# A two-layer recurrent block on one core: the complex scan moved to GpSimd, the last sum to VectorE, TensorE's products spread one to a place

## The chip, the cores and the metric

One core of one Trainium2 chip runs the whole program. Its engines are TensorE (PE; its weight loads are shown as PEld), VectorE (DVE), ScalarE (ACT), GpSimd (POOL) and SyncE (SP), which here issues transfers. The metric is the device time of one execution in microseconds (us).

## The reference, cut to what matters

The input is x of 16 sequences, 128 time steps and 128 features, with one condition vector for each sequence. Two layers follow. Layer 0 is attention and a quantised feed-forward block. Layer 1, which the change concerns, is a pipeline of recurrences:

```python
# 1. a plain recurrence over time on x + the condition
next_h = tanh(xw_t + prev_h @ Wh)
# 2. a diagonal complex recurrence with 64 states, on the h of 1
a = complex(a2[...,0], a2[...,1]) * (rsqrt(a_mag2) * sigmoid(log(a_mag2)))
s_t = a_t * (s_{t-1} + u_t)            # written there as an associative scan
x = x + real(V @ s + xc) @ w_out.T
# 3. a gated recurrence (GRU) on that x
Z = sigmoid(xz + H @ Whz.T + bhz); R = sigmoid(xr + H @ Whr.T + bhr)
H_new = Z*H + (1-Z) * tanh(xh + (R*H) @ Whh.T + bhh);  Y = H_new @ Whq.T + bhq
# 4. a small net for each of 64 units with 8 pairs of inner neurons, on Y
h = relu(s[..., None]*W1 + b1); g = sum_h(h*W2) + b2; x = x + g @ Wout + bout
```

## The kernel before

Features lie on the 128 partitions, and time and sequence on the free axis. Time is cut into 16 chunks (`NCH`) of 8 steps (`CT`) with 16 sequences each (`B`). After the attention stage, all engines walk through 21 *ticks*, k = 0 to 20, each of 8 *steps*, j = 0 to 7. In tick k the plain recurrence (`rnn`) works on chunk k, the preparation of the complex scan (`front`) on chunk k-1, the scan and its output (`scan`) on chunk k-2, the GRU (`gru`) on chunk k-3, the output product of the GRU (`y_`) on chunk k-4 and the last net (`ffn`) on pairs of chunks after that: odd ticks (`par` 1) begin a pair, even ones (`par` 0) end it. So the GRU runs in ticks 3 to 18, in 128 steps one after the other, and everything else is laid between its instructions by hand: every engine runs its list in order, and what is written into step j runs there.

A GRU step goes TensorE (`four` on gate r: L613, L614, L616, L617) → ScalarE `g_r` (L865) → VectorE `rh_hi`, `rh`, `rh_lo` (L1291, L1292, L1304) → TensorE `four` on the candidate → ScalarE tanh into `add` (L885) → VectorE `hg_hi`, `hg`, `hg_lo` (L1351, L1353, L1355) → the next step. Products are float16 in two parts, high and low, 16 columns wide. TensorE has two places in a step for other work: place A after the plain recurrence's `four` and ahead of the candidate's, and place B behind the candidate's. VectorE has two as well: slot 0 between `add` (L1306) and `r_lo` (L1312), and slot 1 behind `hg_lo`.

The scan of a chunk is 8 multiplications (`scan_mul`, L1256), 8 sums (`scan_sum`, L1264 and L1266) and a start (L1247) on VectorE, each waiting for the one before it. Its states are gathered in `s_all` (`scan_all`, L1280, and copies on ScalarE, L898), which TensorE multiplies by `g_out` (`scan_y`, L634). The factors of the scan (`a4`) come from `gate_factor` and `a_quads` (L1233 to L1242). The last net's sum over its 8 pairs of neurons is made by TensorE (`ffn_g`, L645), with diagonal weights `w2_d`. A bias of a gate is added by three products of bfloat16 parts (`bias`, L597). GpSimd works in the attention stage only: it expands keys and values (`kbd` L317, `vbd` L327) and splits weights.

Ticks 7 to 14 run in a hardware loop of two ticks a turn; the others are written out.

Of the kernel before, what the change touches and what calls it, by code (L numbers as in the profile page):

```python
# [21 lines left out]
NI = 64  # L22
# [26 lines left out]
def build(nc, d, out):  # L49

    with ExitStack() as ctx:
# [3 lines left out]
        def sem(name):  # L55
# [87 lines left out]
        ones_b = sb("ones_b", [2, 128], BF16)  # L143
# [15 lines left out]
        inv_a = sb("inv_a", [128, NI])  # L159
        fac_a = sb("fac_a", [128, NI])  # L160
# [24 lines left out]
        w2_d = sb("w2_d", [128, NK, 64])  # L185
# [3 lines left out]
        ld_c, ld_w, ld_u, ld_att, ld_ff, ld_v, ld_rec, ld_l1 = (  # L189
            sem(n) for n in ("ld_c", "ld_w", "ld_u", "ld_att", "ld_ff", "ld_v", "ld_rec", "ld_l1"))  # L190
# [24 lines left out]
        (y_pe, y_cp, i_mm, i_cp, q_re, q_mm, q_x, w2_set, o_mm, g_mm, g_cp, stored) = (sem(n) for n in (  # L215
            "y_pe", "y_cp", "i_mm", "i_cp", "q_re", "q_mm", "q_x", "w2_set", "o_mm", "g_mm", "g_cp", "stored"))
# [4 lines left out]
        def _(sp):  # L221
# [45 lines left out]
            sp.wait_ge(stored, 16 * (NCH // 2))  # L267

        W_LOADS, U_LOADS, ATT_LOADS, FF_LOADS, V_LOADS, L1_LOADS = 16 * 1, 16 * 2, 16 * 5, 16 * 3, 16 * 2, 16 * 18

        @block.gpsimd
        def _(pool):
# [6 lines left out]
            pool.memset(s_end[:, :, :], 0.0).then_inc(zeros_set, 1)  # L279
            pool.memset(s_all[:, :, :, :], 0.0).then_inc(zeros_set, 1)  # L280
# [50 lines left out]
            def attention(c, par, front, back, ahead, ahead2):  # L331
# [6 lines left out]
                if 6 <= c < 8:  # L338
                    inner_weights(c - 6)
# [7 lines left out]
        ZEROS = 8  # L347
# [11 lines left out]
        FFN_AT = ({1: (2, 3), 2: (4, 5), 3: (6, 7)}, {5: (0,), 6: (1,)})  # L359
        RELU_AT = ({0: (6,), 1: (7,)}, {4: (0,), 5: (1, 2), 6: (3, 4), 7: (5,)})  # L360
# [8 lines left out]
        def _(pe):  # L369
# [224 lines left out]
            def bias(ps, w, first):

                for part in range(3):
                    pe.matmul(ps, b_s[:, part, w, :], ones_b[:, :], start=(first and part == 0), stop=False,  # L597
                              skip_group_check=True)
# [6 lines left out]
            def gate_x(w, par, c):  # L605

                pe.matmul(gate(w, par), w_gx[:, w, :], x_all[:, bass.ds(c * CH, CH)], start=False,  # L607
                          stop=False, skip_group_check=True)
# [22 lines left out]
            def scan_y(parts):  # L631

                for w in parts:
                    mm = pe.matmul(bank[6][:, 0:CH], g_out[:, w, :], s_all[:, w, :, :], start=(w == 0), stop=(w == 2))  # L634
                if 2 in parts:
                    mm.then_inc(y_mm, 1)

            def ffn_g(pair, kks):


                if kks:
                    pe.wait_ge(q_re, NK * pair + kks[-1] + 1)
                for kk in kks:
                    half = 64 * (kk % 2)
                    mm = pe.matmul(bank[7][half:half + 64, 0:2 * CH], w2_d[:, kk, :], relu[:, kk, :],  # L645
                                   start=(kk < 2), stop=(kk >= NK - 2))
                    if kk == NK - 1:
                        mm.then_inc(g_mm, 1)

            def tick(k, par, rnn, front, scan, gru, y_, ffn, pair):  # L650
                c1, c2, c3, c4 = k - 1, k - 2, k - 3, k - 4
                odd = 1 - par
                for j in range(CT):
# [19 lines left out]
                    if front and j == 0:  # L673
# [3 lines left out]
                        scan_ax(odd, range(4))  # L677
                    if y_ and j == 2:

                        pe.wait_ge(g_h, CT * c4 + CT)  # L680
                        pe.matmul(bank[6][:, CH * par:CH * par + CH], w_q[:, :], hg[:, par, :, :, 1],
                                  start=True, stop=True).then_inc(y_pe, 1)
                    if scan and j == 3:

                        bias(gate(0, par), 0, True)
                        bias(gate(1, par), 1, True)
# [723 lines left out]
def run_ticks(eng, tick):  # L1410
# [7 lines left out]
    for k in range(7):  # L1418
        one(k)
# [66 lines left out]
```

## Time and profile before

| | |
|---|---|
| median of 3 runs | 494.19 us (492.79 to 494.19) |
| the profiled execution's own time | 494.37 us |
| its span in the trace | 492.6 us |
| TensorE busy | 416.4 us (85%) |
| VectorE busy | 336.1 us (68%) |
| ScalarE busy | 252.0 us (51%) |
| GpSimd busy | 73.1 us (15%) |
| mean granted TensorE clock | 0.673 of full speed |

Busy shares are means over the attention stage (up to about 140 us), ticks 0 to 2 (to about 182 us) and the GRU's ticks (182 to 479 us), which have different limits. What matters is who waits for whom in each.

### The profile page before, as it was taken

To read this page: it belongs to the slowest core of one execution; us is meant where nothing else is said; L and a number is where in the kernel's file an instruction comes from. 1 tells how busy PE (TensorE), PEld (TensorE's weight loads), DVE (VectorE), ACT (ScalarE), POOL (GpSimd) and SP (SyncE) were. 2 spreads that over 40 slices of the span, in tenths; PEclk is the share of its full clock that TensorE was granted. 3 is DMA by queue.
4 is the path that set the end of the run, shared out by engine and by line. 5 is a ranking of instruction groups with operands and counts; after the bars stand their busy time and mean duration, and the time that the engine had idled before them with its cause. 6 is when DMAs were issued, how large, how long until landed. Compare 5 with 4: busy or idle time off the path is not lost.

```text
span 492.6 us, 13158 instructions
## 1 busy us (share of the span) xinstructions
PE 416.4 (85%) x4402; PEld 302.4 (61%) x4402; DVE 336.1 (68%) x1851; ACT 252.0 (51%) x1226; POOL 73.1 (15%) x53
## 2 busy tenths in 40 slices
PE   5767877788989887788998998998998998997765
PEld 4566756666534455676686676686776676675432
DVE  4536556677323768888788788788788789787441
ACT  2623432332445455557657657656656756644534
POOL 3155746765400000000000000000000000000000
PEclk9979989998899995555555555555555555555556
DMA  7311111111100000000000000000000000000000
GB/s 198 83 29 19 19 16 20 22 17 22 16 0 1 0 2 2 2 1 3 2 1 13 2 2 11 0 0 11 0 0 11 0 0 13 0 3 12 1 1 21
DMA packets 26979, 7.09 MB, mean 14 GB/s; under 512 B 21202, under 2 KB 26260, under 8 KB 26932
## 3 DMA queue, kind: packets, MB, share of 16 engines
q1 hardware_dynamic: 26356, 6.28, 5.8%
q8 instruction: 26, 0.43, 0.4%
q10 hardware_dynamic: 576, 0.21, 0.2%
q14 instruction: 21, 0.17, 0.1%
HBM read 4.38 MB, written 2.10 MB: 13 GB/s over the span
## 4 chain that ended last, share of the span: by engine, by line
PE 52%; DVE 33%; ACT 5%; issue 4%; SPq 4%; DMA 1%; POOL 0%; DVEq 0%; POOLq 0%
PE psum L645 7%; PE psum L607 5%; PE psum L616 5%; PE psum L507 5%; PE psum L634 5%; PE psum L548 3%; PE psum L537 2%; DVE rh_hi L1291 2%; ACT g_r L865 2%; PE psum L732 2%; DVE rh_lo L1304 2%; DVE s_all L1280 2%; DVE hg_lo L1355 2%; DVE hg_hi L1351 2%; PE psum L617 2%
## 5 line engine op out<-in xcount | busy, mean ns | idle before, releaser
L865 ACT ACTIVATE g_r<-psum 128x16 f32<-128x16 f32 x128 | 23.6, 184 | 74.3 <-PE psum L617 73.1
L613 PEld LDWEIGHTS psum<-hg_hi,w_lo 128*128 128x128 f16 x254 | 27.6, 109 | 52.8 <-DVE hg_hi L1351 47.3
L613 PE MATMUL psum<-hg_hi,w_lo 128*128 128x16 f16 x254 | 43.4, 190 | 18.0 <-DVE hg_hi L1351 17.7
L645 PE MATMUL psum<-relu,w_d 128*64 128x256 f32 x128 | 43.3, 653 | 1.2 <-ACT relu L926 1.2
L885 ACT ACTIVATE add<-psum 128x16 f32<-128x16 f32 x128 | 23.7, 185 | 39.8 <-PE psum L617 37.6
L1291 DVE TENSOR_TENSOR rh_hi<-g_r,hg 128x16 f16<-128x16 f32 x127 | 22.2, 175 | 31.6 <-ACT g_r L865 29.9
L874 ACT ACTIVATE h_rnn<-psum,b_rnn 128x16 f32<-128x16 f32 x128 | 35.6, 278 | 14.3 <-PE psum L617 13.9
L616 PE MATMUL psum<-hg_lo,w_lo 128*128 128x16 f16 x254 | 36.9, 179 | 4.3
L1312 DVE TENSOR_TENSOR r_lo<-h_rnn,r_hi 128x16 f16<-128x16 f32 x128 | 22.4, 175 | 25.8 <-ACT r_hi L875 16.0
L614 PE MATMUL psum<-hg_hi,w_hi 128*128 128x16 f16 x254 | 39.5, 174 | 0.0
L317 POOL TENSOR_TENSOR kbd<-kv,kmask 128x1024 f32<-128x1024 f32 x16 | 30.8, 1926 | 46.8 <-DMA v_c<-v_dram 24.1
L875 ACT ACTIVATE r_hi<-psum,b_rnn 128x16 f16<-128x16 f32 x128 | 36.3, 283 | 0.0
L926 ACT ACTIVATE relu<-s_ff,b,w 128x256 f32<-128x256 f32 x64 | 35.9, 592 | 0.3
L617 PE MATMUL psum<-hg_lo,w_hi 128*128 128x16 f16 x254 | 35.7, 174 | 0.0
L613 PE MATMUL psum<-rh_hi,w_lo 128*128 128x16 f16 x128 | 26.2, 204 | 9.9 <-DVE rh_hi L1291 9.6
L327 POOL TENSOR_TENSOR vbd<-v_c,vmask 128x1024 f32<-128x1024 f32 x16 | 31.2, 1952 | 12.3 <-DMA v_c<-v_dram 11.3
L1048 DVE TENSOR_TENSOR attn<-psum,prec 128x128 f32<-128x128 f32 x16 | 4.7, 292 | 41.2 <-PE psum L507 41.2
L1351 DVE TENSOR_TENSOR_SCAN hg_hi<-keep,add 128x32 f16<-128x32 f32 x128 | 27.1, 212 | 8.2 <-ACT add L885 8.0
L614 PEld LDWEIGHTS psum<-hg_hi,w_hi 128*128 128x128 f16 x254 | 29.7, 117 | 4.6 <-issue 2.4
L616 PEld LDWEIGHTS psum<-hg_lo,w_lo 128*128 128x128 f16 x254 | 26.4, 104 | 8.7 <-DVE hg_lo L1355 8.2
L634 PE MATMUL psum<-s_all,g_out 128*128 128x128 f32 x96 | 30.7, 457 | 0.0
L607 PE MATMUL psum<-x_all,w_gx 128*128 128x128 f32 (+1 forms) x96 | 30.5, 456 | 0.0
(216 smaller groups left out, 1331.0 us busy)
## 6 DMA issues: line engine op xcount, KB each, us to landing
v_c<-v_dram SPq DMA_DIRECT2D x128, 8.0 KB, 1.7
v_dram<-kv SPq DMA_DIRECT2D x16, 64.0 KB, 1.6
out_t<-x_all SPq DMA_DIRECT2D x8, 128.0 KB, 1.9
x_all<-in_x SPq DMA_DIRECT2D x3, 256.0 KB, 5.6
w_ff<-in_w_ff SPq DMA_DIRECT2D x1, 512.0 KB, 7.7
w_rec<-in_w_rec SPq DMA_DIRECT2D x1, 256.0 KB, 6.2
w_qkv<-in_w_qkv SPq DMA_DIRECT2D x1, 192.0 KB, 2.6
x_all<-in_x SPq DMA_DIRECT2D x1, 192.0 KB, 3.7
```

What stands on the lines that cost most here:

```text
L607: pe.matmul(gate(w, par), w_gx[:, w, :], x_all[:, bass.ds(c * CH, CH)], start=False, stop=False, skip_group_check=True)
L613: pe.matmul(ps, w_lo[:, w, :], hi, start=False, stop=False, skip_group_check=True)
L614: pe.matmul(ps, w_hi[:, w, :], hi, start=False, stop=False, skip_group_check=True)
L616: pe.matmul(ps, w_lo[:, w, :], lo, start=False, stop=False, skip_group_check=True)
L617: pe.matmul(ps, w_hi[:, w, :], lo, start=False, stop=True, skip_group_check=True).then_inc(done, 1)
L634: mm = pe.matmul(bank[6][:, 0:CH], g_out[:, w, :], s_all[:, w, :, :], start=(w == 0), stop=(w == 2))
L645: mm = pe.matmul(bank[7][half:half + 64, 0:2 * CH], w2_d[:, kk, :], relu[:, kk, :], start=(kk < 2), stop=(kk >= NK - 2))
L865: act.activation(g_r[:, :], gate(0, odd)[:, cols], ACT.Sigmoid).then_inc(g_rs, 1)
L874: act.activation(h_rnn[:, par, j, :], ps, ACT.Tanh, bias=b_rnn[:, 0:1]).then_inc(r_h, 1)
L875: act.activation(r_hi[:, :], ps, ACT.Tanh, bias=b_rnn[:, 0:1]).then_inc(r_h16, 1)
L926: act.activation(relu[:, kk, :], s_ff[:, :], ACT.Relu, bias=b1[:, kk:kk + 1], scale=w1[:, kk:kk + 1]).then_inc(q_re, 1)
L1351: dve.tensor_tensor_scan(hg_hi[:, :, :].rearrange("p b s -> p (b s)"), keep_, add_, 0.0, ALU.mult, ALU.add).then_inc(g_h16, 1)
```

## The change

Five things change together. (1) The scan and its factors go from VectorE to GpSimd, which now walks through the ticks as well; the sum of a step is two additions instead of one reduction, so a chunk's scan has 24 instructions in a chain, and the factors have 4. (2) The states are written into `s_hist` as they arise, and TensorE reads them, and `xc`, from where they are: `s_all`, its gathering and ScalarE's copies go. As the two halves of the partitions hold different sequences, each product of `scan_y` is now two, with weights whose other half is zero, on 64 columns each. (3) The sum of the last net is made by VectorE (`inner_sum`), one instruction of 128x256 for each pair of neurons, and ScalarE's `g_s` goes. (4) A gate's bias is one product with 6 rows instead of three with 2; the 6 rows are put together by three small transfers behind the attention stage. (5) TensorE's other products, ScalarE's relu and VectorE's work are placed anew, mostly one to a place; `w_in` and `w_y` are applied in halves. Ticks 7 and 8 are written out, so that the loop covers ticks 9 to 14.

```diff
+            sp.wait_ge(split_b, 5)
+            for part in range(3):
+                sp.dma_start(b_6[2 * part:2 * part + 2, :, :], b_s[:, part, :, :]).then_inc(ld_b, 16)
...
+            def scan_start(c2):
+                pool.wait_ge(u_cp, c2 + 1)
...
+                    pool.wait_ge(y_mm, c2)
+                    pool.tensor_tensor(s_w[:, :, :], s_hist[:, :, CT - 1, :].rearrange("p c b -> p b c"),
+                                       u_first[:, :, :], ALU.add).then_inc(s_init, 1)
+                pool.wait_ge(s_init, c2 + 1)
+            def scan_step(c2, i):
+                at = slice(HB * i, HB * i + HB)
+                new = s_hist[:, :, i, :].rearrange("p c b -> p b c")
+                pool.tensor_tensor(m3[:, at, :, 0:2], a4[:, at, :].rearrange("p b (c k) -> p b c k", c=2),
+                                   bc(s_w[:, :, :], 2, 2), ALU.mult).then_inc(s_m, 1)
+                pool.wait_ge(s_m, CT * c2 + i + 1)
+                pool.tensor_tensor(new, m3[:, at, :, 0], m3[:, at, :, 1], ALU.add).then_inc(s_red, 1)
+                if i < CT - 1:
+                    pool.wait_ge(s_red, CT * c2 + i + 1)
+                    pool.tensor_tensor(s_w[:, :, :], new, m3[:, at, :, 2], ALU.add).then_inc(s_next, 1)
+                    pool.wait_ge(s_next, (CT - 1) * c2 + i + 1)
+            def scan_factors(c1):
...
+                pool.tensor_tensor(fac_a[:, :], root[:, 0, :], inv_a[:, :], ALU.mult).then_inc(a_fac, 1)
...
+            def scan_y(par, w):
+                for h in range(2):
+                    ps = bank[6][:, 0:CH].rearrange("p (t b) -> p t b", t=CT)[:, :, HB * h:HB * h + HB]
+                    state = xc[:, par, 1, 1:CT + 1, :] if w == 2 else s_hist[:, w, :, :]
+                    mm = pe.matmul(ps, g_out[:, h, w, :], state, start=(w == 2 and h == 0), stop=(w == 1),
+                                   skip_group_check=True)
...
+                    if scan and j == 3:
...
+                        scan_y(par, 2)
+                    if scan and j == 4:
+                        scan_y(par, 1)
...
+                    if scan and j == 3:
+                        pe.wait_ge(s_red, CT * c2 + CT)
+                        scan_y(par, 0)
                     if scan and j == 4:
-                        scan_y((0, 1))
...
+                        pe.wait_ge(x_1, c2 + 1)
+                        gate_x(0, par, c2)
...
+            def inner_sum(pair, kk):
+                dve.wait_ge(q_re, NK * pair + kk + 1)
...
+                    dve.scalar_tensor_tensor(g_s[:, :] if kk == NK - 1 else g_t[:, :], relu[:, kk, :],
+                                             w2[:, kk:kk + 1], g_t[:, :], ALU.mult, ALU.add).then_inc(g_acc, 1)
...
+            SUM_SLOT = {(0, 0): 0, (0, 1): 1, (1, 0): 2, (6, 1): 3, (7, 0): 4, (7, 1): 5}
```

GpSimd had nothing behind its last `vbd` of the attention stage. Now one tick on it reads as follows (the start of the scan, then per step the product `m`, the new state in `s_hist` and the next `s_w`; the last rows are the factors of the next chunk's scan):

```order
L350 TENSOR_TENSOR s_w<-s_hist,u_first 128x16 [waits y_mm,u_cp,a_a4]
L358 TENSOR_TENSOR m<-a,s_w 128x16x2 [waits s_init]
L361 TENSOR_TENSOR s_hist<-m 128x8x2 [waits s_m]
L364 TENSOR_TENSOR s_w<-s_hist,m 128x16 [waits s_red]
L358 TENSOR_TENSOR m<-a,s_w 128x16x2 [waits s_next]
...
L372 TENSOR_TENSOR fac_a<-root,inv_a 128x64 [waits a_root,a_inv,a_cp]
L374 TENSOR_TENSOR a<-ax,fac_a 128x64x2 [waits a_fac]
L376 TENSOR_TENSOR a<-ax,fac_a 128x64
L378 TENSOR_TENSOR a<-ax_neg,fac_a 128x64 [waits a_neg]
```

Each row of the scan waits for the one ahead of it, and the factors wait for VectorE and ScalarE as well.

On VectorE, step 0 of tick 6, an even one, stood thus in the kernel before, with the scan's `m` and `s_w` between the GRU's instructions:

```order
L1291 TENSOR_TENSOR rh_hi<-g_r,hg 128x16
L1292 TENSOR_TENSOR rh<-g_r,hg 128x16
L1247 TENSOR_TENSOR s_w<-s_end,u_first 128x16
L1304 TENSOR_TENSOR rh_lo<-rh,rh_hi 128x16
L1306 TENSOR_TENSOR add<-g_z,hg 128x16
L1312 TENSOR_TENSOR r_lo<-h_rnn,r_hi 128x16
L1256 TENSOR_TENSOR m<-a,s_w 128x16x2
L1264 TENSOR_REDUCE s_w<-m 128x16
L1351 SCALAR_TENSOR_TENSOR hg_hi<-keep,add 128x32
L1353 SCALAR_TENSOR_TENSOR hg<-keep,add 128x32
L1355 TENSOR_TENSOR hg_lo<-hg,hg_hi 128x16
```

In the changed kernel a step of the same tick holds the GRU's instructions and at most two slots of other work, here step 1 with a sum of the last net in slot 0 and the magnitude in slot 1:

```order
L1345 TENSOR_TENSOR rh_hi<-g_r,hg 128x16
L1346 TENSOR_TENSOR rh<-g_r,hg 128x16
L1349 TENSOR_TENSOR rh_lo<-rh,rh_hi 128x16
L1351 TENSOR_TENSOR add<-g_z,hg 128x16
L1304 SCALAR_TENSOR_TENSOR g_t<-relu,w,g_t 128x256
L1317 TENSOR_TENSOR r_lo<-h_rnn,r_hi 128x16
L1383 SCALAR_TENSOR_TENSOR hg_hi<-keep,add 128x32
L1385 SCALAR_TENSOR_TENSOR hg<-keep,add 128x32
L1387 TENSOR_TENSOR hg_lo<-hg,hg_hi 128x16
L1250 TENSOR_TENSOR mag<-ax 128x128
L1255 TENSOR_SCALAR rsq<-mag 128x128
```

What the scan had between them is gone, and the sums of 128x256 are new.

TensorE's rows around the scan's output, in tick 6 before: two products of `g_out` in place B of step 4 and one in place A of step 5.

```order
L617 MATMUL psum<-rh_lo,w_hi 128x16
L634 MATMUL psum<-s_all,g_out 128x128 x2
L613 MATMUL psum<-hg_hi,w_lo 128x16
...
L617 MATMUL psum<-r_lo,w_hi 128x16
L634 MATMUL psum<-s_all,g_out 128x128
L613 MATMUL psum<-rh_hi,w_lo 128x16
```

Now two products of 64 columns stand in place A of step 3, two in its place B, and two in place A of step 4, with `gate_x` behind them in place B:

```order
L659 MATMUL psum<-r_lo,w_hi 128x16
L678 MATMUL psum<-xc,g_out 128x8x8 x2
L655 MATMUL psum<-rh_hi,w_lo 128x16
...
L659 MATMUL psum<-rh_lo,w_hi 128x16
L678 MATMUL psum<-s_hist,g_out 128x8x8 x2
...
L678 MATMUL psum<-s_hist,g_out 128x8x8 x2
L655 MATMUL psum<-rh_hi,w_lo 128x16
...
L649 MATMUL psum<-x_all,w_gx 128x128
```

The scan's output moved one step earlier and takes six weight loads of `g_out` instead of three.

## Rows read from the trace of the kernel before

**Rows 1.** Busy shares, granted clock in 40 slices, and the GRU's stretch.
```profile
PE 416.4 (85%) x4402; PEld 302.4 (61%) x4402; DVE 336.1 (68%) x1851; ACT 252.0 (51%) x1226; POOL 73.1 (15%) x53
PEclk9979989998899995555555555555555555555556
182.00:479.00 297.00, 261.20 (x2717) 195.76 (x2717) 236.19 (x1545) 174.19 (x961) 0.00 (x0) 0.50 0.01 4
```
**Rows 2.** The chain that ended last, shares of the span by line.
```profile
PE psum L645 7%; PE psum L607 5%; PE psum L616 5%; PE psum L507 5%; PE psum L634 5%; PE psum L548 3%; PE psum L537 2%; DVE rh_hi L1291 2%; ACT g_r L865 2%; PE psum L732 2%; DVE rh_lo L1304 2%; DVE s_all L1280 2%; DVE hg_lo L1355 2%; DVE hg_hi L1351 2%; PE psum L617 2%
```
**Rows 3.** All of `g_r`; then single ones, the first with ScalarE's copy of `u` (start, duration).
```profile
L865 ACT ACTIVATE g_r<-psum x128: 163/184/186, 182.4 to 478.7; 128x16 f32<-128x16 f32 x128
...
217.98 0.32 ACT L914 ACTIVATE m<-psum 128x112 f32<-128x112 f32 x1
218.42 0.18 ACT L865 ACTIVATE g_r<-psum 128x16 f32<-128x16 f32 x1
...
222.81 0.18 ACT L865 ACTIVATE g_r<-psum 128x16 f32<-128x16 f32 x1 [0.73 <-PE psum L617]
224.90 0.18 ACT L865 ACTIVATE g_r<-psum 128x16 f32<-128x16 f32 x1 [0.38 <-PE psum L617]
...
474.39 0.18 ACT L865 ACTIVATE g_r<-psum 128x16 f32<-128x16 f32 x1 [0.60 <-PE psum L617]
476.55 0.18 ACT L865 ACTIVATE g_r<-psum 128x16 f32<-128x16 f32 x1 [0.97 <-PE psum L617]
```
**Rows 4.** The step between 222.81 and 224.90 in order of time.
```profile
222.81 0.50 PEld L681 LDWEIGHTS psum<-hg,w_q 128*128 128x128 f32 x2
223.02 0.17 DVE L1291 TENSOR_TENSOR rh_hi<-g_r,hg 128x16 f16<-128x16 f32 x1 [0.19 <-ACT g_r L865]
...
223.81 0.18 ACT L885 ACTIVATE add<-psum 128x16 f32<-128x16 f32 x1 [0.30 <-PE psum L617]
224.05 0.21 DVE L1351 TENSOR_TENSOR_SCAN hg_hi<-keep,add 128x32 f16<-128x32 f32 x1
224.41 0.17 DVE L1355 TENSOR_TENSOR hg_lo<-hg,hg_hi 128x16 f16<-128x16 f32 x1
```
**Rows 5.** Groups of TensorE: shapes, count, busy us, mean ns.
```profile
L645 PE MATMUL psum<-relu,w_d 128*64 128x256 f32 x128 | 43.3, 653 | 1.2 <-ACT relu L926 1.2
L634 PEld LDWEIGHTS psum<-s_all,g_out 128*128 128x128 f32 x96 | 22.4, 311 | 0.6 <-issue 0.5
L626 PEld LDWEIGHTS psum<-h_rnn,w_ax 128*64 128x64 f32 x256 | 15.0, 202 | 2.3 <-ACT h_rnn L874 1.5
```
**Rows 6.** Groups of VectorE.
```profile
L1256 DVE TENSOR_TENSOR m<-a,s_w 128x32 f32<-128x32 f32 x128 | 24.0, 187 | 1.3
L1304 DVE TENSOR_TENSOR rh_lo<-rh,rh_hi 128x16 f16<-128x16 f32 x128 | 22.3, 174 | 2.6
L1199 DVE SCALAR_TENSOR_TENSOR rsq_u<-rsq_t,mag 128x128 f32<-128x128 f32 x48 | 13.9, 290 | 0.5
```
**Rows 7.** GpSimd in the attention stage, in order of time.
```profile
73.49 1.93 POOL L317 TENSOR_TENSOR kbd<-kv,kmask 128x1024 f32<-128x1024 f32 x1 [4.03 <-issue]
75.50 1.96 POOL L327 TENSOR_TENSOR vbd<-v_c,vmask 128x1024 f32<-128x1024 f32 x1
77.53 1.04 POOL L295 TENSOR_TENSOR w_d<-ident,w 64x512 f32<-64x512 f32 x1
```
**Rows 8.** A small VectorE instruction while GpSimd works.
```profile
120.16 1.95 POOL L327 TENSOR_TENSOR vbd<-v_c,vmask 128x1024 f32<-128x1024 f32 x1
120.33 1.81 DVE L1119 TENSOR_TENSOR c_lo<-cond,c_hi 128x16 f16<-128x16 f32 x1
```
**Rows 9.** Tick 2's second step, and the end of the program.
```profile
170.47 0.10 PEld L616 LDWEIGHTS psum<-r_lo,w_lo 128*128 128x128 f16 x1 [1.49 <-DVE r_lo L1312]
...
487.50 0.20 PEld L645 LDWEIGHTS psum<-relu,w_d 128*64 128x64 f32 x4 [0.69 <-ACT relu L926]
488.73 0.70 PE L729 MATMUL psum<-g_s,w_y 128*128 128x256 f32 x2 [0.57 <-ACT g_s L917]
```

More of the change, by code:

```diff
@@ L348, in cond_psum, with tick @@
+            def tick(k, par, rnn, front, scan, gru, y_, ffn, pair):
+                c1, c2 = k - 1, k - 2
+                if scan:
+                    scan_start(c2)
+                    for i in range(CT):
+                        scan_step(c2, i)
+                if front:
+                    scan_factors(c1)
+            run_ticks(pool, tick)
+        ZEROS = 7
         def cond_psum(g):
@@ L590, in _, with bias @@
             pe.wait_ge(split_b, 5)
-            pe.wait_ge(w2_set, 2)
+            pe.wait_ge(ld_b, 48)
             pe.wait_ge(split_c, 2)
[L594 to L598, printed above, removed]
+            def bias(ps, w):
+                pe.matmul(ps, b_6[:, w, :], ones_b[:, :], start=False, stop=False, skip_group_check=True)
             def rnn_in(k, par):
@@ L629, in scan_ax, with inner_in, inner_out @@
                         mm.then_inc(a_mm, 1)
[L631 to L635, printed above, removed]
-                    mm.then_inc(y_mm, 1)
[L638 to L648, printed above, removed]
+            def scan_y(par, w):
[4 more added lines that the diff above has]
+                                   skip_group_check=True)
+                if w == 1:
+                    mm.then_inc(y_mm, 1)
+            def inner_in(pair, half):
+                at = slice(CH * half, CH * half + CH)
+                mm = pe.matmul(bank[7][:, 256 + CH * half:256 + CH * half + CH], w_in[:, :], y_g[:, at],
+                               start=True, stop=True)
+                if half == 1:
+                    mm.then_inc(i_mm, 1)
+            def inner_out(pair, half):
+                at = slice(CH * half, CH * half + CH)
+                if half == 0:
+                    pe.wait_ge(g_acc, NK * pair + NK)
+                mm = pe.matmul(bank[7][:, at], w_y[:, :], g_s[:, at], start=True, stop=True)
+                if half == 1:
+                    mm.then_inc(q_mm, 1)
             def tick(k, par, rnn, front, scan, gru, y_, ffn, pair):
@@ L911, in tick @@
                         act.wait_ge(u_mm, c1 + 1)
+                        if not (isinstance(c1, int) and c1 == 0):
+                            act.wait_ge(s_next, (CT - 1) * c1)
                         u = bank[4][:, 256:384].rearrange("p (c n) -> p n c", c=2)
@@ L923, in tick @@
                         act.wait_ge(i_cp, pair + 1)
-                    if ffn:
-                        for kk in RELU_AT[par].get(j, ()):
-                            act.activation(relu[:, kk, :], s_ff[:, :], ACT.Relu, bias=b1[:, kk:kk + 1],
-                                           scale=w1[:, kk:kk + 1]).then_inc(q_re, 1)
+                    if ffn and j in RELU_AT[par]:
+                        kk = RELU_AT[par][j]
+                        if not (isinstance(pair, int) and pair == 0):
+                            act.wait_ge(g_acc, NK * pair - NK + kk + 1)
+                        act.activation(relu[:, kk, :], s_ff[:, :], ACT.Relu, bias=b1[:, kk:kk + 1],
+                                       scale=w1[:, kk:kk + 1]).then_inc(q_re, 1)
             run_ticks(act, tick)
@@ L1416, in one @@
              5 <= k <= NCH + 4, (k - 5) // 2)
-    for k in range(7):
+    for k in range(9):
         one(k)
-    with eng.Fori(1, NCH // 2 - 3) as i:
+    with eng.Fori(2, NCH // 2 - 3) as i:
         tick(2 * i + 5, 1, True, True, True, True, True, True, i)
```

317 lines of the change are left out of this document (136 added, 181 removed).

## The prediction

> **What bounds the kernel now.** I read the page's busy shares first [rows 1]: TensorE is busy for 416.4 us of a span of 492.6, VectorE for 336.1, GpSimd for 73.1. Then the window of the GRU's ticks, 182 to 479 us, whose figures after the length are the busy time of TensorE, its weight loads, VectorE, ScalarE and GpSimd, then the granted clock [rows 1]. TensorE is busy for 261.2 of 297 us, GpSimd for none, and the clock is 0.50 in all of it, the lower of its two levels (1.2 GHz); the row of slices says the same. So every TensorE price below is one at 1.2 GHz. The chain that ended last [rows 2] is shared out over many small lines. What stands highest besides the attention stage and the GRU's own products is work laid between the steps: the last net's sums (L645, 7%) and the scan's output (L634, 5%).
>
> The measure for the GRU is the distance of one `g_r` from the next. The 128 of them start at 182.4 to 478.7 us, so 127 steps take 296.3 us, or 2.33 each, and a tick of eight 18.67 [rows 3]. Single steps come down to 2.09 (222.81 to 224.90), and a step of the last tick, in which VectorE has next to nothing else to do, takes 2.16 [rows 3]. So a step has a floor of about 2.14, between those two and nearer to the one that stands alone, and other work put 0.19 on top: 128 times that is some 24 us, which is what this change can win at most in the GRU.
>
> The step of 2.09 tells how much fits beside it [rows 4]. `w_q` loads its weights for 0.50 us in place A, and `rh_hi` still starts 0.21 after `g_r`, tanh 1.00 after it, `hg_hi` 0.24 after that, and the last `hg_lo` ends 0.32 us before the next `g_r`. One product of that size in a place costs nothing.
>
> **The change part by part.** The sum is made against the profiled execution's own time, 494.37 us; the median of the runs is 494.19, so they are alike. About 0.3% (1.5 us) can be told from no change.
>
> *One product a place, the scan off VectorE, the last sum off TensorE, one bias product.* TensorE loses 128 products of 0.653 us, 43.3 us in all [rows 5], VectorE gains 128 sums. A sum of 128 columns with one scalar takes 0.290 us [rows 6]; one of 16 columns 0.174 [rows 6], so 112 columns more are 0.116 us, and 128 more than 128 are 0.13: I put a sum of 256 columns at 0.42. VectorE has its pause for it in slot 0, while TensorE works on the candidate and tanh follows: from `rh_hi` at 223.02 to `hg_hi` at 224.05 are 1.03 us [rows 4], of which four small instructions behind `rh_hi` at intervals of some 0.1 to 0.17 us need about 0.6, so 0.43 are free. Slot 1 lasts from `hg_lo` to the next `rh_hi`, some 0.6. A sum fits each, and costs the path nothing; if the cover were gone, it would cost up to 0.42 a sum, eight a pair of ticks. The GRU's 127 steps at the floor: 127 × 2.14 = 271.8 instead of 296.3, that is −24.5.
>
> *The scan's output in halves.* A `g_out` load takes 0.311 us for 128 columns' products and `w_ax` 0.202 for 64 [rows 5], 0.109 for 64 columns more. The load of 128 rows of float32 weights thus has about 0.2 of its own that halving the columns doesn't save: two products of two instructions at 0.22 are 0.87 us where one product's two were 0.62, and 0.87 is longer than the 0.5 us of `w_q` that a place A hid [rows 4]. Steps 3 and 4 have it in place A, where the candidate's product stands behind it: 0.87 less what is hidden, some 0.43, late (bounds 0, if the place hides it whole, to 0.43). Place B's pair ends while tanh and `hg` run. 15 ticks × 2 × 0.43 = +12.9.
>
> *Tick 2 and the end.* In tick 2 TensorE waited 1.49 us for `r_lo`, behind the scan on VectorE [rows 9]; that goes: −1.5 (0 to −1.5). At the end, from the last relu's products at 487.50 to `w_y` at 488.73 are 1.23 us [rows 9]; one sum of 0.42 and a half product's load instead: −0.5. SP issues the three small bias transfers behind the attention's last load; TensorE waits for them once, ahead of tick 0, while the attention's last products still run, so I put them at nothing; uncovered they would cost one transfer, once.
>
> *GpSimd's scan, its own length.* The trace has no small GpSimd instruction of this kind. Of 1024 elements one takes 1.93, of 512 1.04 [rows 7], so 0.14 plus 1.76 ns an element: 0.17 us for 16 and 0.20 for 32. The next one that depends on it starts 0.08 later (73.49 + 1.93 to 75.50) [rows 7]. 24 instructions are then 8 × 0.28 + 16 × 0.25 = 6.2 us. The chain may start when ScalarE's copy of `u` is there, 0.12 us before the tick's first `g_r` (217.98 + 0.32 to 218.42) [rows 3], and its last state is due at place B of step 3: 3 × 2.14, 0.43 of the late step and about 1.0 for the place, with the 0.1 some 8.0 us. It ends 1.8 early. GpSimd has nothing else to run there.
>
> *What GpSimd does to VectorE.* This is the term that the trace bounds worst. `c_lo`, 16 columns with two operands in SBUF, took 1.81 us beside a GpSimd multiplication, and ended at 122.14, 0.03 after that ended at 122.11 [rows 8]; one of the same size takes 0.174 [rows 6]. So a VectorE instruction with two operands in SBUF waits for GpSimd's running one to end. Six on the GRU's path are of that kind: `rh_hi`, `rh`, `rh_lo`, `hg_hi`, `hg`, `hg_lo`. If one comes at any moment, and GpSimd holds VectorE up for h of every 0.255 us, it waits h²/(2 × 0.255) on average. The bounds: h is only the elements' 0.03 (nothing lost) or the whole 0.17 to 0.20 (0.08 each, 0.47 a step). I take h = 0.10, about halfway, for the rows don't tell when the hold begins: 0.02 × 6 = 0.12 a step, over 2.9 steps 0.35 a tick, and 0.1 for the four factor instructions of 64 and 128 elements: 0.45 × 15 = +6.8 (bounds +1 and +28).
>
> The Trainium skill, in "SBUF — State Buffer", section "Terms", says that VectorE and GpSimd share one port pair as an exclusive lock, held for the full instruction, and that the loser blocks. `c_lo` agrees as far as the end goes [rows 8]. By it the term would be +28, which is the first rival below.
>
> Sum: 494.4 − 24.5 + 12.9 − 1.5 − 0.5 + 6.8 = 487.6. I forecast 487.5 us.
>
> **The rivals.**
>
> *GpSimd holds VectorE for its whole instruction.* For it: `c_lo` ended with the GpSimd instruction, not midway [rows 8]. Against it: 0.14 of the 0.17 us is a fixed part that grows with no element [rows 7], in which it may not touch memory. Price: 0.5 a step over three steps and 0.4 for the factors, 1.9 a tick, 28 in 15 ticks: 487.6 − 6.8 + 28 = 509. It ends slower from 13.6 us, 0.9 us a tick, on (h of about 0.14).
>
> *GpSimd's chain comes late.* If an instruction with its pause takes more than 8.0/24 = 0.33 us, TensorE waits in place B of step 3 with the next step's products queued behind it, and the GRU stands. The rest of the tick, from there to the next `u`, is about 8 × 2.14 + 0.86 − 8.0 = 10.0, so a tick is 24 instructions plus 10.0, and passes today's 18.67 at 0.36. At 0.40 it is 19.6: +0.93 × 15 = 14, less 2 for tick 2 and the end and 1.2 for tick 18, which has no scan: 505. For it: a pause between short instructions, each with a wait, may be longer than 0.08, and VectorE's sums may hold GpSimd up too. Against it: 0.255 leaves 0.08 per instruction.
>
> *GpSimd hardly meets VectorE* (h near 0.03): 487.6 − 6.8 + 1 = 482, and with the halves hidden in place A partly or wholly (another −6 to −13) down to 470.
>
> *The interference eats the gain* (h about 0.14): within 1.5 us of 494.4.
>
> By the Trainium skill, "GPSIMD Engine Reference", section 4.1, additions and multiplications of tiles belong on VectorE, GpSimd being about twice as slow with two operands; VectorE's multiplication of the scan takes 0.187 [rows 6] against my 0.20, and so small a tile shows little of that.
>
> **How the numbers follow.** The forecast (483 to 492.9) has 0.36; GpSimd hardly meeting VectorE (470 to 483) 0.17; no difference (492.9 to 495.9) 0.12; the whole instruction held (496 to 513) 0.21; the late chain (496 to over 520) 0.14. So faster 0.53, same 0.12, slower 0.35. The range reaches from 474, which leaves out some 0.04 below, to 512, which leaves out the longer chains, some 0.06: 474 to 512. The likeliest case's own range is 483 to 492.9.
>
> **What would show it.** Steps 3 and 4 at about 2.57, the others near 2.14, with the ticks' first three 0.1 longer; GpSimd's multiplications near 0.20 and additions near 0.17 with pauses of 0.08, its last state before step 3's place B, and no wait of TensorE for it. VectorE's `rh_hi` and `hg_hi` beside GpSimd's instructions would be the ones that are longer than now, and by how much tells h. The clock should stay at 0.50. I am wrong if GpSimd's instructions have a pause of 0.15 or more, if VectorE's long instructions spread over the path, or if a place A with two half products hides them or a sum of 256 columns doesn't fit its slot.

## The result and the profile after

The changed kernel takes 482.6 us (median of 4 runs, 480.9 to 483.5) against 493.56 for the kernel before beside it: a ratio of 0.975, 95% interval 0.972 to 0.979. The medians are 11.0 us apart, the ratio makes it some 12; 6.7 were forecast. The profiled execution took 480.92 us, 13.45 less than the one of before, and its span is 479.1.

These are the busy shares and the clock by slices on the page, then the window of the GRU's ticks (columns as in [rows 1]), then all of `g_r`:

```profile
PE 400.3 (84%) x4306; PEld 308.8 (64%) x4306; DVE 318.8 (67%) x1547; ACT 242.6 (51%) x1202; POOL 192.3 (40%) x498
PEclk9979999999899996555555555555555555555555
```

```profile
180.00:465.00 285.00, 250.91 (x2652) 205.05 (x2652) 218.09 (x1256) 165.99 (x937) 111.60 (x412) 0.50 0.01 4
```

```profile
L928 ACT ACTIVATE g_r<-psum x128: 184/185/187, 180.5 to 464.5; 128x16 f32<-128x16 f32 x128
```

The clock is at its lower level as in [rows 1]. The 127 steps take 284.0 us instead of 296.3 [rows 3], so 12.3 of the 13.45 us come from the GRU's ticks; 1.9 come from ahead of them, and the end lost 0.7. Of the 1.9, 1.7 are there before the ticks begin: the first product of `r_lo` in tick 0 starts at 141.06 instead of 142.77. In the runs below it starts at 140.3 to 145.5 and the first `g_r` at 179.3 to 184.9, so that this part is within what changes from run to run. From the one to the other it takes 39.4 us where it took 39.6. The distances of the starts of `g_r`, by step of the tick, show where:

```
step            0     1     2     3     4     5     6     7
before tick 10  2.31  2.27  2.27  2.43  2.29  2.17  2.29  2.35
before tick 11  2.48  2.21  2.19  2.31  2.40  2.25  3.31  2.44
after  tick 4   2.15  2.21  2.09  2.33  2.43  2.08  2.34  2.09
after  tick 10  2.19  2.09  2.09  2.57  2.63  2.09  2.29  2.12
after  tick 11  2.21  2.08  2.09  2.48  2.65  2.09  2.29  2.09
after  tick 17  2.19  2.36  2.23  2.36  2.27  2.16  2.15  2.15
```

Odd ticks lost the step of 3.31, where two sums of the last net stood on TensorE. In tick 11 of the kernel before, `hg_hi` had ended at 347.02, but its products stood behind these sums:

```profile
347.32 1.11 PE L645 MATMUL psum<-relu,w_d 128*64 128x256 f32 x2
348.37 0.20 PE L613 MATMUL psum<-hg_hi,w_lo 128*128 128x16 f16 x1
```

In the changed kernel, steps 1, 2, 5 and 7 are at 2.08 to 2.12 in the loop (ticks 9 to 14; step 7 of tick 14 is at 2.17), step 0 has 0.1 on top, and steps 3, 4 and 6 have 0.2 to 0.55.

**Step 3: GpSimd's chain.** The chain that ended last runs through GpSimd from the start of tick 10 to step 3. Its groups by line and shape (count, busy us, mean ns), and then its first and last links (start, length):

```profile
L358 POOL TENSOR_TENSOR m<-a,s_w 128x32 f32<-128x32 f32 x128 | 36.5, 285 | 10.0
L361 POOL TENSOR_TENSOR s_hist<-m 128x16 f32<-128x16 f32 x128 | 30.4, 238 | 10.0
L364 POOL TENSOR_TENSOR s_w<-s_hist,m 128x16 f32<-128x16 f32 x112 | 27.9, 250 | 8.8
```

```profile
305.00 0.24 POOL s_w L350
305.25 0.04 issue
305.32 0.43 POOL m L358
305.76 0.07 issue
305.82 0.22 POOL s_hist L361
...
312.89 0.23 POOL s_hist L361
313.12 0.04 issue
313.16 1.11 PE psum L678 x4
```

24 instructions take 8.1 us, 0.34 each with the pause, where 0.255 was put. TensorE stood for it, by its row of weight loads: 

```profile
313.16 0.93 PEld L678 LDWEIGHTS psum<-s_hist,g_out 128*128 128x128 f32 x4 [0.20 <-POOL s_hist L361]
```

**Step 6: the factors.** In tick 4, VectorE's and GpSimd's instructions of the same stretch:

```profile
213.01 0.34 DVE L1383 TENSOR_TENSOR_SCAN hg_hi<-keep,add 128x32 f16<-128x32 f32 x1 [0.16 <-ACT add L948]
213.51 0.30 DVE L1387 TENSOR_TENSOR hg_lo<-hg,hg_hi 128x16 f16<-128x16 f32 x1
...
212.96 0.32 POOL L372 TENSOR_TENSOR fac_a<-root,inv_a 128x64 f32<-128x64 f32 x1 [7.08 <-DVE inv_a L1292]
213.35 0.43 POOL L374 TENSOR_TENSOR a<-ax,fac_a 128x128 f32<-128x128 f32 x1
```

`hg_hi` ends 0.07 behind the first of them (213.28) and takes 0.34 instead of 0.21 [rows 4]; `hg_lo` ends 0.03 behind the second (213.78) and takes 0.30 instead of 0.17. Both stand on the path: step 6 is 0.25 longer than its neighbours.

**The scan's small instructions** hold VectorE up too, but by little:

```profile
216.39 0.22 POOL L361 TENSOR_TENSOR s_hist<-m 128x16 f32<-128x16 f32 x1
216.69 0.24 POOL L364 TENSOR_TENSOR s_w<-s_hist,m 128x16 f32<-128x16 f32 x1
...
216.44 0.20 DVE L1345 TENSOR_TENSOR rh_hi<-g_r,hg 128x16 f16<-128x16 f32 x1 [0.53 <-ACT g_r L928]
216.76 0.21 DVE L1349 TENSOR_TENSOR rh_lo<-rh,rh_hi 128x16 f16<-128x16 f32 x1
```

`rh_hi` overlaps GpSimd's instruction for 0.17 us and is only 0.03 longer, `rh_lo` 0.04: each ends 0.02 to 0.04 behind GpSimd's. So, as far as these rows show, a small VectorE instruction needs what GpSimd holds only near its own end. The Trainium skill, "SBUF — State Buffer", section "Terms", has the loser of the shared port pair blocked for the full instruction; the ends here agree with it, and the price, 0.03 or 0.04 for an overlap of 0.17, is far below a wait for the whole one.

**The end.** The last sum and what follows it:

```profile
474.14 0.48 DVE L1304 SCALAR_TENSOR_TENSOR g_s<-relu,w,g_t 128x256 f32<-128x256 f32 x1
474.77 1.20 PE L696 MATMUL psum<-g_s,w_y 128*128 128x128 f32 x4 [4.40 <-DVE g_s L1304]
```

A sum takes 0.48, not 0.42, and `w_y` follows in four products, 1.20 us, where two, 0.70, stood [rows 9].

### The profile page after: what moved, and what is told of

Its sections match the earlier page's. It is cut to its first block, busy times and chain, and to the rows that moved or that the text cites. A ratio compares the mean times of both kernels' runs of the same rounds, so it can differ in the third digit from the quotient of the medians.

```text
span 479.1 us, 13169 instructions
## 1 busy us (share of the span) xinstructions
PE 400.3 (84%) x4306; PEld 308.8 (64%) x4306; DVE 318.8 (67%) x1547; ACT 242.6 (51%) x1202; POOL 192.3 (40%) x498
## 4 chain that ended last, share of the span: by engine, by line
PE 42%; DVE 25%; POOL 11%; issue 9%; ACT 5%; SPq 5%; DMA 2%; POOLq 0%; DVEq 0%
PE psum L678 8%; PE psum L658 5%; PE psum L649 5%; PE psum L551 4%; POOL m L358 4%; DVE hg_hi L1383 3%; DVE hg_lo L1387 3%; PE psum L592 3%; POOL s_hist L361 3%; POOL s_w L364 3%; ACT add L948 2%; PE psum L581 2%; PE psum L760 2%; DVE hg L1385 2%; PE psum L659 2%
## 5 line engine op out<-in xcount | busy, mean ns | idle before, releaser
L372 POOL TENSOR_TENSOR fac_a<-root,inv_a 128x64 f32<-128x64 f32 x16 | 5.1, 320 | 136.3 <-DVE inv_a L1292 136.3
L655 PE MATMUL psum<-hg_hi,w_lo 128*128 128x16 f16 x254 | 46.0, 188 | 8.7 <-DVE hg_hi L1383 8.6
L655 PEld LDWEIGHTS psum<-hg_hi,w_lo 128*128 128x128 f16 x254 | 29.4, 116 | 25.3 <-DVE hg_hi L1383 23.7
L1383 DVE TENSOR_TENSOR_SCAN hg_hi<-keep,add 128x32 f16<-128x32 f32 x128 | 30.2, 236 | 21.8 <-ACT add L948 18.5
L656 PE MATMUL psum<-hg_hi,w_hi 128*128 128x16 f16 x254 | 42.5, 174 | 0.0
L649 PE MATMUL psum<-x_all,w_gx 128*128 128x128 f32 (+1 forms) x96 | 36.2, 482 | 5.9 <-DVE x_all L1359 5.9
L358 POOL TENSOR_TENSOR m<-a,s_w 128x32 f32<-128x32 f32 x128 | 36.5, 285 | 10.0
L988 ACT ACTIVATE relu<-s_ff,b,w 128x256 f32<-128x256 f32 x64 | 37.2, 592 | 0.1
L678 PE MATMUL psum<-s_hist,g_out 128*128 128x64 f32 x128 | 34.2, 421 | 0.7
L361 POOL TENSOR_TENSOR s_hist<-m 128x16 f32<-128x16 f32 x128 | 30.4, 238 | 10.0
```

Source lines behind the costliest of these rows:

```text
L358: pool.tensor_tensor(m3[:, at, :, 0:2], a4[:, at, :].rearrange("p b (c k) -> p b c k", c=2), bc(s_w[:, :, :], 2, 2), ALU.mult).then_inc(s_ ...
L361: pool.tensor_tensor(new, m3[:, at, :, 0], m3[:, at, :, 1], ALU.add).then_inc(s_red, 1)
L655: pe.matmul(ps, w_lo[:, w, :], hi, start=False, stop=False, skip_group_check=True)
L656: pe.matmul(ps, w_hi[:, w, :], hi, start=False, stop=False, skip_group_check=True)
L678: mm = pe.matmul(ps, g_out[:, h, w, :], state, start=(w == 2 and h == 0), stop=(w == 1), skip_group_check=True)
L988: act.activation(relu[:, kk, :], s_ff[:, :], ACT.Relu, bias=b1[:, kk:kk + 1], scale=w1[:, kk:kk + 1]).then_inc(q_re, 1)
```

## The experiments

The edits are made to the changed kernel, but where another one is named; times are medians beside its 482.6 us, ratios are to the kernel before in the same call (the changed kernel's is 0.975).

**Less of the scan on GpSimd.**

```diff
-                    for i in range(CT):
-                        scan_step(c2, i)
+                    scan_step(c2, 0)
```

> Leaves out seven of the eight steps of the scan on GpSimd (21 of its 24 instructions a tick), so the states of those steps are zeros. Theory A (GpSimd's small instructions cost VectorE's path next to nothing, and only their chain, 0.1 to 0.2 us late at step 3 of ticks 6 to 15, costs time): steps 0 to 2 stay at 2.09 to 2.19, step 3 of ticks 6 to 15 falls from 2.5 to 2.33, and the whole by 2 to 3 us, to about 480. Theory B (the prediction's: small waits of VectorE add up to some 0.35 us a tick): steps 0 to 2 fall as well, and the whole by 6 to 8 us, to about 475.

478.3 us, ratio 0.967 (0.963 to 0.971). The 127 steps take 281.1 us instead of 284.0 (`g_r` from 180.4 to 461.5). Step 3 of ticks 6 to 15 falls to 2.33 (2.39 and 2.40 in ticks 15 and 7), which is 1.9 us in all; steps 1 and 2 of those ticks were 2.09 and stay so. Step 0 falls by 0.04 to 0.1 there, step 1 of ticks 3 to 5 by 0.1, and ticks 16 and 17 lose 0.3 each in steps 1 and 2: another 1.9 us. Against that, step 6 outside the loop grows from 2.34 to 2.45, 0.9 us in eight ticks, for the factors now meet `hg` and `hg_lo` there (in tick 4 `hg_lo` takes 0.42 us beside a GpSimd instruction of 0.43, and ends just behind it). So theory A holds for the late chain, and VectorE's small waits are worth 1.9 us, more than its next to nothing and far less than the 5.3 of the prediction (0.35 in 15 ticks).

**No factors on GpSimd.** The last three instructions become one of 8 columns, the first is cut to 8.

```diff
-                pool.tensor_tensor(fac_a[:, :], root[:, 0, :], inv_a[:, :], ALU.mult).then_inc(a_fac, 1)
+                pool.tensor_tensor(fac_a[:, 0:8], root[:, 0, 0:8], inv_a[:, 0:8], ALU.mult).then_inc(a_fac, 1)
```

> Cuts the four instructions of the factors on GpSimd to two of 8 columns a tick, so the factors are zeros. Theory A (GpSimd's long instructions hold up hg_hi and hg_lo of step 6 for about 0.13 us each): step 6 falls from 2.34 to about 2.09, 0.25 in 16 ticks, the whole by 3.5 to 4 us. Theory B (0.1 us a tick, as the prediction has it): 1 to 2 us.

478.9 us, ratio 0.968 (0.963 to 0.972). Step 6 falls from 2.34 (2.29 in the loop) to 2.09 in ticks 3 to 15 and to 2.16 in tick 16, the 127 steps from 284.0 to 280.6: 3.4 us. Theory A; the factors cost more than twice what was put (1.5).

**One half of the scan's output.**

```diff
-                for h in range(2):
+                for h in range(1):
```

> Leaves out one of the two products of 64 columns in each of the three places of the scan's output. Theory A (what a place A can't hide of the second half product makes steps 3 and 4 longer): step 4 falls from 2.4 to 2.65 down to about 2.15, step 3 from 2.5 to about 2.25 since GpSimd's chain is still late there, 0.6 us in 15 ticks, the whole by 8 to 10 us. The other theory (those steps wait for GpSimd's chain and for the sum of x, not for the second half): 1 to 4 us.

470.8 us, ratio 0.953 (0.948 to 0.957); the steps take 274.1 us. Step 3 is at 2.09 to 2.21 (2.42 in tick 5), step 4 at 2.08 to 2.22. The second half product in a place is what makes both steps long; 9.9 us hang on it, a little more than the first theory's middle.

**A longer chain.**

```diff
+                if i in (2, 4, 6):
+                    pool.tensor_tensor(new, m3[:, at, :, 0], m3[:, at, :, 1], ALU.add).then_inc(s_dup, 1)
+                    pool.wait_ge(s_dup, 3 * c2 + i // 2)
```

> Three instructions of a tick's chain on GpSimd are issued twice (the new state of steps 2, 4 and 6 of the chunk). Theory A (the chain has no slack at place B of step 3 in ticks 6 to 15 and 0.1 to 0.4 us in the others): three more at 0.33 us make step 3 longer by 1.0 us in 10 ticks and by 0.6 to 0.9 in 4 or 5, the whole by 12 to 14 us, to about 496. Theory B (the chain is ahead by over 1 us, its price is VectorE's small waits): at most 1 us.

495.5 us, ratio 1.002 (0.999 to 1.005): three instructions a tick undo the whole gain. The waits by releaser show it, 0.95 us a tick:

```profile
PE psum L681 <- POOL s_hist L364: 14.3, 15, 1.2
```

Step 3 goes from 2.5 to 3.4 or 3.6 in the loop, the loop's other steps stay. The chain has no slack: this is the second rival of the prediction, met at its edge.

**Bias in three products again.**

```diff
-                pe.matmul(ps, b_6[:, w, :], ones_b[:, :], start=False, stop=False, skip_group_check=True)
+                for part in range(3):
+                    pe.matmul(ps, b_s[:, part, w, :], ones_b[0:2, :], start=False, stop=False,
+                              skip_group_check=True)
```

> Undoes one part: a gate's bias is three products of 2 rows again, nine in place A of step 7 instead of three. If a place A hides some 0.5 us and no more (three of these take about 0.4 there), nine take some 1.0 and step 7 grows from 2.09 to about 2.5, 0.4 in 16 ticks, the whole by 5 to 7 us. If bias products are hidden anyway: at most 1 us.

488.8 us, ratio 0.987 (0.981 to 0.992). In tick 9's step 7 nine products take 1.14 us in place A, and the step 2.57 instead of 2.09:

```profile
305.85 1.14 PE L641 MATMUL psum<-ones_b,b_s 2*128 2x128 bf16 x9
```

So a place A hides some 0.66 us, the 1.14 less the 0.48 by which the step grew, and one bias product a gate is worth 6 us in this arrangement.

**Half products of 64 rows.** The weights of the other half are zeros; they and their rows of states are left away, and the halves go to two banks.

```diff
-                    ps = bank[6][:, 0:CH].rearrange("p (t b) -> p t b", t=CT)[:, :, HB * h:HB * h + HB]
+                    ps = (bank[6][:, 0:CH // 2], bank[4][:, 384:384 + CH // 2])[h]
+                    rows = slice(64 * h, 64 * h + 64)
...
-                    mm = pe.matmul(ps, g_out[:, h, w, :], state, start=(w == 2 and h == 0), stop=(w == 1),
+                    mm = pe.matmul(ps, g_out[rows, h, w, :], state, start=(w == 2), stop=(w == 1),
```

> Each half product of the scan's output takes only the 64 rows of weights and states that are its own (no rows of zeros), the two halves into different banks, and the sum of x is made in two instructions of 64 columns. If the time of such a product is its rows' or the two run beside each other: steps 3 and 4 fall from 2.5 each to 2.1 to 2.3, 0.5 a tick, the whole by 4 to 8 us. If a load's time is that of its 128 columns alone: no change in step 3, step 4 longer by the second sum, 0 to +3 us.

474.5 us, ratio 0.959 (0.953 to 0.964). The four instructions of a place (two for each float32 product), weight loads and products, in tick 10 (place A and B of step 3):

```profile
307.75 0.51 PEld L679 LDWEIGHTS psum<-xc,g_out 64*128 64x128 f32 x4
308.97 0.51 PEld L679 LDWEIGHTS psum<-s_hist,g_out 64*128 64x128 f32 x4 [0.40 <-POOL s_hist L361]
...
307.75 0.69 PE L679 MATMUL psum<-xc,g_out 64*128 64x64 f32 x4
```

Four loads take 0.51 us instead of 0.93 and fit in place A. Step 4 outside the loop falls to 2.09 to 2.19; what is left of step 3 is GpSimd's chain, for which TensorE now waits 0.40. The single loads of place A start in pairs, at 307.75 and 307.76 and at 307.92 and 307.93, and take 0.29 and 0.33 us, as long as those of 128 rows in the changed kernel (0.29 and 0.33, one behind the other). So the two halves run beside each other, and half the rows don't load faster.

**The bias at step 4.** In the loop, step 4 is 2.65 though its products are those of tick 4 with 2.43. TensorE's next product, which stood in its place B, waits for `x_1`; the bias products, which wait for nothing, take its place.

```diff
                     if scan and j == 4:
-                        pe.wait_ge(x_1, c2 + 1)
-                        gate_x(0, par, c2)
+                        for w in range(3):
+                            bias(gate(w, par), w)
```

> The three bias products go from place A of step 7 to place B of step 4, where a product that waited for the sum of x stood; that one and the next two go to places A and B of step 5 and A of step 7. Theory A (in ticks 9 to 14 step 4 takes 2.65 since TensorE waits there for x, which VectorE adds late): step 4 falls to about 2.35 there, and by up to 0.1 in the other ticks, the whole by 2 to 3 us. If the two half products ahead of it set step 4: at most 0.5 us.

479.4 us, ratio 0.968 (0.962 to 0.974). Step 4 falls from 2.65 to 2.44 in the loop, by 0.1 in ticks 3, 4, 6 to 8 and 15, and hardly in ticks 5, 16 and 17: 1.9 us in all.

**Both together**

> The edits of the two kernels ahead of it together, as a version that may beat both. If each does what its first theory says: 6 to 11 us less, 472 to 477. If neither: 482 to 485.

472.4 us, ratio 0.952 (0.947 to 0.958): steps 3 and 4 are at 2.08 to 2.29 but for one of 2.47. By the steps both edits count (step 4 in the loop is at 2.40 with the first alone and at 2.20 with both); the interval overlaps that of the first alone.

**The scan starts earlier.** This kernel is built on the one with both.

```diff
-                pool.wait_ge(u_cp, c2 + 1)
+                pool.wait_ge(u_one, c2 + 1)
...
-                        act.activation(u_first[:, :, :], u[:, 0:HB, :], ACT.Copy)
+                        act.activation(u_first[:, :, :], u[:, 0:HB, :], ACT.Copy).then_inc(u_one, 1)
```

> The version with both edits, and GpSimd's scan starts when the first part of u is copied, not all of it. Theory A (the chain is late at place B of step 3 by 0.1 to 0.2 us in ticks 6 to 15): the chain starts 0.1 to 0.2 earlier, step 3 falls from 2.17 to 2.29 down to 2.09 to 2.15, the whole by 1 to 2 us, to about 471. If step 3 is set by TensorE's own work: no change.

471.3 us, ratio 0.955 (0.953 to 0.957). The intervals don't tell it from the kernel ahead. In the profile step 3 falls from 2.23 to 2.13 in ticks 6 and 8 and from 2.29 to 2.19 in tick 7, and by 0.01 or less in ticks 9 to 15: three of the ten ticks that were expected.

**The floor: 2.09 and 2.15.** Undisturbed steps take 2.09 in ticks 3 to 15 and 2.15 in ticks 16 to 18, which lack the plain recurrence. All links of a step last as long in both but one, from tanh to `hg_hi`: 0.29 us against 0.22. Six runs add parts of what is missing there, on old data; the third is built on the version that starts the scan earlier, the others on the changed kernel.

> Adds work, leaves none out: in ticks 16 to 18, which have no plain recurrence, TensorE runs its four products all the same, on old data. The steps with it take 2.09 and those without it 2.15 at least. If TensorE's being idle makes the floor 2.15: the undisturbed steps of ticks 17 and 18 fall to 2.09. If it is VectorE's being idle ahead of hg_hi (tanh to hg_hi 0.29 there, 0.24 elsewhere): they stay at 2.15, or grow by up to 0.1 for the products.

> Adds work, leaves none out: in ticks 16 to 18 VectorE runs the subtraction of r_lo all the same, on old data, ahead of hg_hi. If VectorE's being idle there makes the floor 2.15: hg_hi starts 0.24 behind tanh and the undisturbed steps of ticks 17 and 18 fall to 2.09 to 2.11, about 1 us in all. If it is TensorE's: they stay at 2.15.

> The version ahead of it with VectorE's added subtraction in ticks 16 to 18. If VectorE's being idle makes the floor there: 1 us less than that version. If not: no change.

The first two took 481.7 and 480.1 us in a run each, with steps of 2.15 as before; the third 471.05, ratio 0.955 (0.952 to 0.959), no difference. Neither theory of these runs, TensorE's pause or VectorE's, holds as tried.

> Adds work, leaves none out: in ticks 16 to 18 ScalarE runs the two tanh of the plain recurrence all the same, on old data, between keep and the GRU's tanh. In the steps of 2.15 all links last as long as in those of 2.09, but tanh to hg_hi, which is 0.29 instead of 0.22 to 0.24. If ScalarE's pause ahead of its tanh is behind it (0.6 against about 0.1): tanh to hg_hi falls to 0.24 or less and the undisturbed steps of ticks 17 and 18 to 2.09. If VectorE's pause: they stay at 2.15.

> Adds work, leaves none out: the two tanh of the kernel ahead of it and VectorE's subtraction behind the second of them, as with the plain recurrence, so that VectorE has an instruction shortly ahead of hg_hi. If either engine's pause makes the 0.05: the undisturbed steps of ticks 17 and 18 fall to 2.09. If neither: 2.15.

> Adds work, leaves none out: in ticks 16 to 18 VectorE runs four subtractions on old data ahead of hg_hi, so that it pauses for 0.1 us instead of 0.4. If VectorE's pause makes the 0.05: the undisturbed steps of ticks 17 and 18 fall to 2.09. If ScalarE's: 2.15.

485.0, 481.5 and 481.4 us in a run each. 2.15 again in all three, in the third even with VectorE's pause down to 0.17 us, and its four instructions made some other steps longer. None of the pauses tried makes the 0.06: in ticks 17 and 18 of the changed kernel the link is 0.29 behind pauses of VectorE from 0.06 to 0.66 us. What is left is what stands in VectorE's list: with the plain recurrence the wait for `g_zhs` is taken ahead of `r_lo`; without it, it stands with the wait for tanh ahead of `hg_hi`, two waits for one instruction.

```diff
-                    if gru and rnn:
+                    if gru:
                         dve.wait_ge(g_zhs, n + 1)
                     if rnn:
                         rnn_rest(k, par, j)
+                    elif gru:
+                        dve.tensor_tensor(r_lo[:, :], h_rnn[:, 1, CT - 1, :], r_hi[:, :], ALU.subtract)
...
-                        if not rnn:
-                            dve.wait_ge(g_zhs, n + 1)
```

> In ticks 16 to 18 hg_hi waits for two things, the product of z and ScalarE's tanh, since there is no subtraction of r_lo ahead of it to take the first wait. Here an added subtraction on old data takes it, and hg_hi waits for tanh alone, as in ticks 3 to 15; no work is left out. If the second wait makes the 0.05: tanh to hg_hi falls from 0.29 to about 0.22, the undisturbed steps of ticks 17 and 18 from 2.15 to 2.09, the whole by about 1 us. If it is something that the plain recurrence does elsewhere: they stay at 2.15.

480.1 us, ratio 0.971 (0.965 to 0.977). Undisturbed steps of ticks 17 and 18 are at 2.09. ScalarE's tanh and `hg_hi` in tick 18 of the changed kernel, and then of this one:

```profile
456.92 0.19 ACT L948 ACTIVATE add<-psum 128x16 f32<-128x16 f32 x1 [0.64 <-PE psum L659]
457.21 0.22 DVE L1383 TENSOR_TENSOR_SCAN hg_hi<-keep,add 128x32 f16<-128x32 f32 x1 [0.52 <-ACT add L948]
```

```profile
456.31 0.18 ACT L948 ACTIVATE add<-psum 128x16 f32<-128x16 f32 x1 [0.63 <-PE psum L659]
456.53 0.23 DVE L1383 TENSOR_TENSOR_SCAN hg_hi<-keep,add 128x32 f16<-128x32 f32 x1 [0.24 <-ACT add L948]
```

0.29 became 0.22. Unlike the run with the same subtraction and the wait left where it was, this one reaches 2.09: the second wait is the cause. Step 1 of ticks 16 and 17 went from 2.37 and 2.36 to 2.08 as well. The three ticks take 49.6 us instead of 51.1, although step 3 of tick 16, where GpSimd's chain is late now too, grew from 2.30 to 2.53. The medians are 2.5 apart, and the intervals of the two ratios overlap.

The same edit in the version that starts the scan earlier:

> The version with the half products of 64 rows, the bias at step 4 and the early start of the scan, and with the wait of the kernel ahead of it. If the second wait makes the 0.05: about 1 us less than the 471.3 of that version, 469.5 to 471.5; if not, no change.

470.15 us, ratio 0.950 (0.944 to 0.955), with 127 steps in 273.0 us (`g_r` from 180.7 to 453.7). It beats both kernels; its lead over the two versions ahead of it is too small for these runs to tell.

## Why the prediction was right in its sign and short by nearly half

The terms of its sum, and what the profile and the runs measured (us, against the profiled execution's own time):

| term | put | measured | from |
|---|---|---|---|
| 127 steps at the floor | −24.5 | −29.5 | 104 × 2.09 + 23 × 2.15 = 266.8 |
| half products in steps 3 and 4 | +12.9 | +9.5 | steps 3 and 4 above the floor, 11.4, less the chain; 1.9 of it is a wait for `x_1` |
| GpSimd's chain late | 0 | +1.9 | step 3 without the scan |
| VectorE held by the scan | +5.3 | +1.9 | steps 0 to 2 without the scan |
| VectorE held by the factors | +1.5 | +3.4 | the run without them |
| rest of the steps | 0 | +0.5 | what is left of 284.0 |
| tick 2 | −1.5 | −0.2 | tick 0 to the first `g_r`, 39.4 for 39.6 |
| ahead of tick 0 | 0 | −1.7 | 141.06 for 142.77, within what changes from run to run |
| the end | −0.5 | +0.7 | span behind the last `g_r`, 14.6 for 13.9 |
| sum | −6.8 | −13.5 | |

**The step that failed is the floor**, "about 2.14, between those two and nearer to the one that stands alone". It was mis-sized by 0.05 in 104 steps, 5 us, most of what the forecast was short; the other misses, below, go both ways. The step that stood alone, 2.16 in the last tick [rows 3], was taken as the purest one. It was the special one: in ticks 16 to 18, and only there, `hg_hi` carries a second wait. 2.09 [rows 3], with work in every place, was the floor of 104 steps. In the step of 2.09 `hg_hi` starts 0.24 behind tanh [rows 4]; in the one of 2.16, from 475.40 to 475.69, 0.29:

```profile
475.40 0.19 ACT L885 ACTIVATE add<-psum 128x16 f32<-128x16 f32 x1 [0.64 <-PE psum L617]
475.69 0.22 DVE L1351 TENSOR_TENSOR_SCAN hg_hi<-keep,add 128x32 f16<-128x32 f32 x1 [0.52 <-ACT add L885]
```

That link was not compared. The run that takes the second wait ahead shows in the changed kernel what it is worth, 0.29 against 0.22.

**The half products** were right in place and mechanism and mis-sized: 9.5 instead of 12.9, some 0.32 for each of 30 steps instead of 0.43. One half product left away brought both steps back to about 2.1. Place A alone costs less still: in tick 10's step 3 the candidate's last product starts 1.04 us behind `g_r` (312.88 for 311.84), in tick 9's step 7 0.79 (304.17 for 303.38), so 0.25 late. The prediction took the 0.5 us of `w_q` for all that a place A hides; by the run with nine bias products it hides some 0.66. The other 1.9 us are TensorE's wait for `x_1` in step 4, which the sum doesn't have and which went with the bias at step 4.

**What GpSimd does to VectorE** was put at 6.8 and measured at 5.3, but made up otherwise. For the scan 5.3 was too much; whether h of 0.10 or the meeting at any moment was wrong, these runs don't tell. For the factors 0.1 a tick was too little, since two of them meet `hg_hi` and `hg_lo` of step 6 in every tick up to 16. The first rival fell by its price, 28 us. Its mechanism is not refuted: in the rows shown, a VectorE instruction that meets one of GpSimd ends 0.02 to 0.08 behind it, but one of 0.17 us loses little by that beside one of 0.22.

**GpSimd's own chain** was the second miss. The 0.14 + 1.76 ns an element gave 0.17 and 0.20 from instructions of 512 and 1024 elements [rows 7]; measured are 0.220 and 0.245 at the least, and 0.238 to 0.285 on average with VectorE beside. The chain even starts earlier than put, 0.47 us ahead of tick 10's first `g_r` instead of 0.12, but the 1.8 us of slack were in truth none. The second rival named the place and the point, 0.33 an instruction, and the kernel sits at 0.34: 1.9 us lost, and with three instructions more it was no faster than the kernel before.

**Right** were the bias product in a place A, the clock, and that VectorE's sums fit their slots, though at 0.48. In tick 2 the wait of 1.49 us did go, but tick 1 had become 1.3 us longer (14.04 for 12.74 between its first product of `r_lo` and tick 2's), so that next to nothing was gained ahead of the GRU; why it did isn't traced. The end was wrong in sign. The piece that was put came as put: 0.63 us from the last sum to `w_y`, where 1.23 stood. But the last sum starts 9.60 us behind the last `g_r`, where the last relu's products stood 8.79 behind it, and the halves of `w_y` take 0.50 more; neither was in the sum.

## What to carry to other kernels

A floor is read from the steps that are to remain, link by link; a step that looks undisturbed may carry a wait that those don't have. When a serial chain is moved to an engine with nothing else to do, price its instructions with their pauses at their own size, for extrapolating from large ones missed a third, and put the sum beside the moment at which its result is due. Where two engines hold each other up, what counts is which instructions meet at which place: in VectorE's waits, two long ones that meet the path cost 3.4 us here, and the scan's 24 short ones 1.9.

## What was not expected of the hardware

- A second wait ahead of an instruction cost 0.06 to 0.07 us on VectorE, in a step of 2.15, though its semaphore had long been set.
- Two products of 64 rows each, from the two halves of the partitions into two banks, run beside each other: their loads take 0.51 us where the same with 128 rows took 0.93, and the products 0.69.
- GpSimd's additions of 16 columns take 0.22 us at the least and its multiplications of 32 take 0.245, with 0.08 between dependent ones; VectorE's took 0.17 to 0.19 [rows 6].
